# Scatters of dispatched tokens spread over seven batches, the combine of expert rows moved to ScalarE and GpSimd, and register loads placed behind a step's first products

## The chip, the cores and the metric

The kernel runs on one core of a Trainium2 chip. A core has a matrix engine (TensorE, PE in the rows, with PEld for its weight loads), a vector engine (VectorE, DVE), a scalar engine (ScalarE, ACT), a general engine (GpSimd, POOL), and SyncE (SP), which here issues most transfers. Each engine follows its own queue of instructions in program order, and semaphores hold them together. The metric is the device time of one execution in microseconds (us).

## The reference: what is computed

Two transformer blocks on 16 sequences of 256 tokens with 128 features, all fp32, each with gates and shifts made from a conditioning vector.

```python
# block 0
h = _layernorm(x) * (1 + ca) + sa
x = x + ga * _L0_attn_ref(h, ...)          # 8 heads, windowed: stage 1
h = _layernorm(x) * (1 + cb) + sb
x = x + gb * _L0_ffn_ref(h, ...)           # 16-head causal attention (stage 2), then 8 experts, top 2
# inside _L0_ffn_ref, behind its attention:
topv, topi = jax.lax.top_k(probs, 2)
o = silu(flat @ Wg[e]) * (flat @ Wu[e]) @ Wd[e]
moe_out = sum over the token's two experts of w * o
out = jnp.clip(residual + moe_out, -100.0, 100.0)
# block 1
x = x + ga * _L1_attn_ref(h, ...)          # 16 heads, no mask: stage 3
x = x + gb * _L1_ffn_ref(h, ...)           # 8 experts with a capacity, top 1
```

## The kernel before

**Stages.** Three attention stages follow one another, each over 16 batches (one batch is one sequence: 2 blocks of 128 tokens). `CFGS[0]`, `[1]` and `[2]` are stages 1, 2 and 3. Between stages 2 and 3 stand the dispatched experts of block 0: 36 steps, each on two tiles of 128 slots. Behind stage 3 come the experts of block 1.

**A stage.** `run` gives each engine a `start`, then `segment(c, b, r)` for batch 0, a loop of three rounds of four batches (RING = 4), the last three batches written out, and `finish`. A segment walks over the heads (h = 0 to 15). For batch b it computes the exponentials and the products with the values; for b+1 the row maxima (`row_max`, L1813 on VectorE, of scores that TensorE made at L2012); for b+2 the preparation (statistics, norm, projections, rope); for b-1 the rest (turn, output projection, routing logits). The names of `order(c)` say at which head each of these pieces stands. An engine's queue in a segment is thus fixed by this table.

**Routing and scatter.** In stage 2, `FIRST_ROUTES` gives the (batch, head) places at which pieces of the top-2 routing run: softmax pieces, ranks by a product with triangular ones, and positions in the slot table. `TURNS` lists which token blocks a turn covers. Turn 0 covers 24 of 32 blocks in batches 13 and 14, turn 1 four more in batch 15, turn 2 the last four behind the stage. GpSimd then writes each block's rows into the slot table with two indirect DMAs (`scatter0`, L707), one per choice; `scatter0_beside` places them in batches 14 and 15, one block per head.

**Experts.** In a step TensorE makes the up products (`up`, L1172), the down products of two steps before (`down`, L1195), turns rows (L1163) and activations (L1183). Both `up` and `down` first read the experts of their two tiles into registers (`value_load`).

**Combine.** In stage 3 the rows that the experts made are gathered by GpSimd (`gather_pair`, L737, four indirect DMAs a batch, for batch b+3 at the start of segment b) into `y_pair` (in the rows `ht_all`, whose memory it shares). VectorE's `combine` (L1082 to L1100) weights the two rows of each token, adds them to the residual, clips, multiplies by the gate and adds to `x_all`. It stands at head 0 of segment b for batch b+2, ahead of that batch's statistics (L1693 to L1700).

## Time and profile before

| what | us |
|---|---|
| median of three runs (1830.39 to 1840.39) | 1836.8 |
| the profiled execution, its own time | 1841.53 |
| its span, from the first to the last instruction | 1839.4 |
| stage 2 and the end of its routing, 348 to 930 | 582 |
| dispatched experts, 970 to 1106 | 136 |
| stage 3, 1106 to 1700 | 594 |
| TensorE busy, of the span | 1386.7 (75%) |
| VectorE busy | 877.7 (48%) |
| ScalarE busy | 667.4 (36%) |
| GpSimd busy | 511.1 (28%) |

Times within the execution are counted from the start of the span. The granted clock is TensorE's, as a share of full speed; over the whole span it is 0.855. Busy shares are averages over stages with different limits, so the rows below look at single stages. "Issue" as a releaser means that the engine waited for nothing that the profile shows; "remote" or "another core or an unknown queue" that the semaphore it waited for came from a place that the profile does not name.

### The profile page before, as it was taken

The numbers are of one execution on the slowest core, as the hardware profiler recorded it, in microseconds if no ns is written. First come the engines' busy times: TensorE is split into PE (matmuls) and PEld (weight loads), VectorE is DVE, ScalarE is ACT, GpSimd is POOL, SyncE is SP. The second block draws the span as 40 slices with busy tenths as digits, with TensorE's granted clock in tenths as the row PEclk, the third lists the DMA queues.
The fourth block names the chain that finished last, engine by engine and source line by source line (L and its number), as shares of the span: only waits on it lengthen the run. The fifth ranks groups of instructions, "written<-read, shape, count | busy, mean of one in ns | idle before, by whom it ended". The sixth has DMA issues, their size and how long they took to land.

```text
span 1839.4 us, 30693 instructions
## 1 busy us (share of the span) xinstructions
PE 1386.7 (75%) x9474; PEld 919.2 (50%) x9474; DVE 877.7 (48%) x2337; ACT 667.4 (36%) x1503; POOL 511.1 (28%) x768
## 2 busy tenths in 40 slices
PE   4899999688989888974428985677787777783670
PEld 2677767466666666653215553344344344441450
DVE  2555555255555545561134444566556666653013
ACT  1344444334444444531213431334334344351220
POOL 1222222222222222226410005233234233216115
PEclk9899999789999999976659995688679788895795
DMA  7121212000000000001022221000000000201323
GB/s 256 31 109 72 107 71 74 12 6 7 4 9 4 7 6 1 1 2 48 32 61 76 69 58 42 8 11 21 13 11 21 13 11 21 51 1 36 99 79 84
DMA packets 71922, 75.75 MB, mean 41 GB/s; under 512 B 9488, under 2 KB 53808, under 8 KB 71376
## 3 DMA queue, kind: packets, MB, share of 16 engines
q1 hardware_dynamic: 65616, 61.14, 10.6%
q0 software_dynamic: 6144, 12.60, 2.4%
q8 instruction: 84, 1.38, 0.3%
q14 instruction: 78, 0.64, 0.1%
HBM read 37.46 MB, written 36.24 MB: 40 GB/s over the span
## 4 chain that ended last, share of the span: by engine, by line
PE 55%; DVE 14%; issue 10%; POOL 10%; ACT 4%; another core or an unknown queue 3%; DMA 1%; SPq 1%; DVEq 1%; ACTq 0%; POOLq 0%
PE ps_out L2092 10%; PE ps_max L2012 5%; PE ps_work L1949 4%; DVE row_max L1813 4%; PE ps_four L1172 4%; PE ps_four L2038 3%; PE ps_max L2002 2%; PE ps_four L1924 2%; PE ps_four L2002 2%; PE ps_four L1929 2%; PE ps_max L1195 2%; PE ps_max L1264 2%; PE ps_four L1949 2%; PE ps_four L1255 2%
## 5 line engine op out<-in xcount | busy, mean ns | idle before, releaser
L1813 DVE TENSOR_REDUCE row_max<-ps_max 128x3 f32<-128x384 f32 (+1 forms) x640 | 370.6, 604 | 160.2 <-PE ps_max L2012 142.0
L1651 ACT ACTIVATE attn_f<-ps_four 128x384 f32<-128x384 f32 (+1 forms) x640 | 329.9, 532 | 284.3 <-PE ps_four L2038 252.7
L2012 PE MATMUL ps_max<-k_st,q_st 24*128 24x256 f32 (+2 forms) x1280 | 280.1, 359 | 84.0 <-DVE row_max L1813 76.2
L2092 PE MATMUL ps_out<-attn_f,v_all 128*9 128x256 f32 (+3 forms) x2560 | 327.1, 382 | 4.7 <-issue 3.9
L2012 PEld LDWEIGHTS ps_max<-k_st,q_st 128*128 128x128 f32 (+1 forms) x1280 | 188.3, 214 | 153.8 <-DVE row_max L1813 86.3
L2038 PE MATMUL ps_four<-q_st,k_st 26*128 26x256 f32 (+2 forms) x1280 | 250.3, 336 | 4.2 <-issue 4.0
L2038 PEld LDWEIGHTS ps_four<-q_st,k_st 128*128 128x128 f32 (+1 forms) x1280 | 177.9, 210 | 4.1 <-ACT attn_f L1651 2.2
L2092 PEld LDWEIGHTS ps_out<-attn_f,v_all 128*9 128x9 f32 (+1 forms) x2560 | 102.8, 95 | 144.6 <-issue 45.4
L2002 PE MATMUL ps_max<-masks,ident_bf 128*128 128x256 bf16 (+1 forms) x384 | 120.5, 314 | 40.3 <-DVE row_max L1813 30.9
L2002 PE MATMUL ps_four<-masks,ident_bf 128*128 128x256 bf16 (+1 forms) x384 | 119.5, 311 | 24.5 <-ACT attn_f L1651 12.6
L1439 POOL TENSOR_TENSOR split<-rope_ab 128x256 fp32r<-128x256 f32 (+1 forms) x80 | 57.7, 721 | 264.9 <-DVE rope_ab L1731 264.8
L1410 POOL TENSOR_TENSOR var_eps<-mean_var,var_eps 128x2 f32<-128x2 f32 x48 | 9.3, 194 | 431.8 <-DVE mean_var L1700 431.7
L1949 PE MATMUL ps_work<-split,select 128*128 128x256 f32 (+2 forms) x576 | 106.9, 309 | 4.2 <-ACT k_st L1579 1.8
L1949 PEld LDWEIGHTS ps_work<-split,select 128*128 128x128 f32 (+2 forms) x576 | 82.1, 199 | 15.9 <-ACT k_st L1579 8.4
L1172 PE MATMUL ps_four<-wgu,h_both 128*128 x144 | 73.5, 634 | 13.9 <-ACT h_both L783 13.4
L2002 PEld LDWEIGHTS ps_max<-masks,ident_bf 128*128 128x128 bf16 x384 | 40.4, 105 | 80.6 <-DVE row_max L1813 49.7
L707 POOL DMA_INDIRECT slots_dram<-ht_all,pair_put x64 | 61.8, 966 | 53.8 <-issue 42.0
L1824 DVE TENSOR_TENSOR max_t<-ps_four,max_t 16x256 fp32r<-16x256 f32 (+1 forms) x48 | 19.8, 413 | 114.9 <-ACT max_t L1623 106.7
L1059 DVE SCALAR_TENSOR_TENSOR ht_all<-ht_all,ps_four 128x512 f32<-128x512 f32 x36 | 24.7, 687 | 91.8 <-ACT ht_all L789 91.8
L737 POOL DMA_INDIRECT ht_all<-y_dram,get_now x64 | 62.0, 969 | 18.1 <-issue 17.9
L1831 DVE TENSOR_TENSOR q_st<-q_st,ps_four 128x512 fp32r<-128x512 f32 x48 | 33.0, 687 | 66.7 <-PE ps_four L2117 52.2
L2002 PEld LDWEIGHTS ps_four<-masks,ident_bf 128*128 128x128 bf16 x384 | 37.9, 99 | 51.9 <-DVE q_st L1831 14.3
(274 smaller groups left out, 2231.1 us busy)
## 6 DMA issues: line engine op xcount, KB each, us to landing
slots_dram<-attn_f SPq DMA_DIRECT2D x80, 256.0 KB, 3.1
h_tok<-slots_dram SPq DMA_DIRECT2D x72, 64.0 KB, 1.8
y_dram<-y_tok SPq DMA_DIRECT2D x36, 128.0 KB, 1.8
wd<-in_L_ffn_W SPq DMA_DIRECT2D x16, 256.0 KB, 2.8
mod<-mod_dram SPq DMA_DIRECT2D x16, 192.0 KB
x_all<-in_L_attn_x SPq DMA_DIRECT2D x8, 256.0 KB, 6.8
gates_all<-in_select SPq DMA_DIRECT2D x2, 1024.0 KB, 8.3
mod<-mod_dram SPq DMA_DIRECT2D x16, 128.0 KB
```

What stands on the lines that cost most here:

```text
L707: nc.gpsimd.indirect_dma_start(slots0_dram[:], bass.IndirectOffsetOnAxis(ap=pair_put[:, n, k:k + 1], axis=0), hn_all[:, k, :], None).then_ ...
L737: nc.gpsimd.indirect_dma_start(y_pair[:, r, n, k, :], None, y0_dram[:], bass.IndirectOffsetOnAxis(ap=get_now[:, r, n, k:k + 1], axis=0)).t ...
L1172: last = nc.tensor.matmul(gu_banks[s % 2][:, t, :], x_t[:, s % 2, t * P:(t + 1) * P], wgu[:, :, bass.ds(experts[t], 1), :].rearrange("p i ...
L1195: last = nc.tensor.matmul(ps_max[:, 1, at:at + D], act_t[:, s % 2, c, t, :], wd[:, bass.ds(experts[t], 1), c, :].rearrange("p o d -> p (o ...
L1439: nc.gpsimd.tensor_tensor(split[0:m, i, 0, :], rope_a[0:m, i, :], rope_b[0:m, i, :], ALU.add)
L1651: nc.scalar.activation(probs[:, h % 4, 0:w], ps_exp[:, h % 3, 0:w], ACT.Exp, scale=c.scale).then_inc(exp_done, 1)
L1813: nc.vector.tensor_reduce(row_max[:, r2, 0:blocks, h], src, AX_X, ALU.max).then_inc(max_done, 1)
L1949: last = nc.tensor.matmul(bank[:, g * S:(g + 1) * S], select[0:rows, 2 * i + part, 2 * (j % 2) + g, :], split[0:rows, i, part, :], start=( ...
L2002: nc.tensor.matmul(bank[:, 0:3 * P].rearrange("p (n m) -> p n m", n=3)[:, blocks, :], ident_bf[:], masks[:, side, blocks, :], start=True, ...
L2012: ins = nc.tensor.matmul(bank[:, at:at + keys.stop], q_st[rows, r, g, k * P:(k + 1) * P], k_st[rows, r, c.k_group(h), keys], start=not c.c ...
L2038: ins = nc.tensor.matmul(bank[:, k * S:(k + 1) * S - first], k_st[rows, r, c.k_group(h), k * P:(k + 1) * P], q_st[rows, r, g, first:S], st ...
L2092: last = nc.tensor.matmul(ps_out[base:base + c.hd + 1, at + first:at + S], v_tok[c.index][:, r, kb, h // (c.heads // c.kv), :], probs[:, h ...
```

## The change

Four edits. First, stage 2 has one loop round less, so batches 9 to 15 are written out; the 24-block turn is split into 16 blocks (batches 9 and 10) and 8 blocks (batches 13 and 14), and the turns are renumbered. Second, the scatters go to fixed heads of batches 10 to 15 by a table `SCATTERS`. Third, in stage 3 ScalarE weights the gathered rows (`scale_pair`, head 6), GpSimd adds them (`combine_pair`, head 8), VectorE clips (`clip_pair`, head 11) and GpSimd gates and adds to `x_all` (`gate_pair`, head 13), for batch b+3 in segment b; batch 2's old combine moves to the stage's start, and the statistics wait for the last addition. Fourth, the register loads of `up` of the next step and of `down` are made together, behind the up products.

```diff
             segment(c, 0, 0)
-            with eng.Fori(0, (NB - RING) // RING) as g:
+            rounds = 2 if c.index == 1 else 3
+            with eng.Fori(0, rounds) as g:
                 for r in range(RING):
                     segment(c, g * RING + (1 + r), (1 + r) % RING)
-            for b in range(NB - RING + 1, NB):
+            for b in range(rounds * RING + 1, NB):
                 segment(c, b, b % RING)
...
-        TURNS = ((0, 0, 24, 12), (0, 24, SOON, NB - 2), (0, SOON, NB * BLK, NB),
+        TURNS = ((0, 0, 16, 8), (0, 16, 24, 12), (0, 24, SOON, NB - 2), (0, SOON, NB * BLK, NB),
                  (1, 0, SOON, NB + NB - 2), (1, SOON, NB * BLK, 2 * NB))
+        LAST0, SOON1, LAST1 = 3, 4, 5
...
-        FIRST_ROUTES = {"best": ((13, 2), (15, 2)), "exp": ((13, 3), (15, 3)), "first": ((13, 4), (15, 4)),
-                        "second": ((13, 7), (15, 6)), "rank_mm": ((13, 15), (15, 8)), "rank": ((14, 0), (15, 10))}
+        FIRST_ROUTES = {"best": ((9, 2), (13, 2), (15, 2)), "exp": ((9, 3), (13, 3), (15, 3)),
+                        "first": ((9, 4), (13, 4), (15, 4)), "second": ((9, 7), (13, 7), (15, 6)),
+                        "rank_mm": ((9, 15), (13, 15), (15, 8)), "rank": ((10, 0), (14, 0), (15, 10))}
+        SCATTERS = {2 + 4 * k: k for k in range(16)}
+        SCATTERS.update({66 + 3 * k: 16 + k for k in range(8)})
+        SCATTERS.update({92 + k: 24 + k for k in range(4)})
...
-            at = (b - 14) * 16 + h - 2
-            if at == 0:
+            at = (b - 10) * 16 + h
+            if at == 2:
                 pool.wait_ge(zero_store, 16 * (8 + ZEROED))
-                may_scatter0(pool, 0)
-            if 0 <= at < 24:
-                scatter0(pool, at)
-            if b == 15 and h >= 12:
-                if h == 12:
-                    may_scatter0(pool, 1)
-                scatter0(pool, 24 + h - 12)
+            for turn, first in enumerate((2, 66, 92)):
+                if at == first:
+                    may_scatter0(pool, turn)
+            if at in SCATTERS:
+                scatter0(pool, SCATTERS[at])
...
+        def combine_pair(pool, b, r):
+
+            pool.wait_ge(scaled, b - 2)
+            nc.gpsimd.tensor_tensor(y_sum, y_pair[:, r, 0], y_pair[:, r, 1], ALU.add).then_inc(comb_add, 1)
+            pool.wait_ge(comb_add, b - 2)
+            nc.gpsimd.tensor_tensor(y_sum, y_sum, res_all[:, bass.ds(b * BLK, BLK), :], ALU.add).then_inc(comb_both, 1)
+
+        def gate_pair(pool, b, r):
+
+            xs = x_all[:, bass.ds(b * BLK, BLK), :]
+            pool.wait_ge(comb_clip, b + 1)
+            nc.gpsimd.tensor_tensor(y_sum, y_sum, gates_all[:, bass.ds(b, 1), :].to_broadcast([P, BLK, D]), ALU.mult
+                                    ).then_inc(comb_gated, 1)
+            pool.wait_ge(comb_gated, b + 1)
+            nc.gpsimd.tensor_tensor(xs, xs, y_sum, ALU.add).then_inc(comb_done, 1)
+
...
+        def scale_pair(act, b, r):
+
+            r2 = r % 2
+            act.wait_ge(pair_load[r], 16 * (b - r) + 64)
+            nc.scalar.copy(w_now[:, r2], pair_w[:, :, bass.ds(b * BLK, BLK)]).then_inc(w_copied, 1)
+            act.wait_ge(w_copied, b + 1)
+            for n in range(2):
+                for k in range(BLK):
+                    last = nc.scalar.activation(y_pair[:, r, n, k, :], y_pair[:, r, n, k, :], ACT.Identity,
+                                                scale=w_now[:, r2, n, k:k + 1])
+            last.then_inc(scaled, 1)
...
+        def clip_pair(dve, b):
+
+            dve.wait_ge(comb_both, b + 1)
+            nc.vector.tensor_scalar(y_sum, y_sum, CLIP, -CLIP, ALU.min, ALU.max).then_inc(comb_clip, 1)
...
+            def experts_of(s):
+                return [pe.value_load(tile_ids[0:1, 1, 2 * s + t:2 * s + t + 1], min_val=0, max_val=E0 - 1)
+                        for t in range(2)]
+
+            def up(s, experts):
...
+            for_up, for_down = experts_of(0), None
             for s in range(STEPS + 2):
                 if s < STEPS:
-                    up(s)
+                    up(s, for_up)
+                ready = for_down
+                if s + 1 < STEPS:
+                    for_up = experts_of(s + 1)
+                if 0 < s <= STEPS:
+                    for_down = experts_of(s - 1)
                 if s > 1:
-                    down(s - 2)
+                    down(s - 2, ready)
...
+                    if h == 8 and c.index == 2 and (not isinstance(b, int) or b + 3 < NB):
+                        combine_pair(pool, b + 3, (r + 3) % RING)
+                    if h == 13 and c.index == 2 and (not isinstance(b, int) or b + 3 < NB):
+                        gate_pair(pool, b + 3, (r + 3) % RING)
...
+                    if h == 6 and c.index == 2 and (not isinstance(b, int) or b + 3 < NB):
+                        scale_pair(act, b + 3, (r + 3) % RING)
...
                     if lead:
+                        dve.wait_ge(comb_done, b + 1)
...
+                if c.index == 2:
+                    combine(dve, 2, 2)
...
-                    if c.index == 2 and h == 0 and flags(b)[1]:
-                        combine(dve, b + 2, (r + 2) % RING)
...
+                    if h == 11 and c.index == 2 and (not isinstance(b, int) or b + 3 < NB):
+                        clip_pair(dve, b + 3)
```

**GpSimd, end of stage 2.** The next rows are GpSimd's queue before, from the routing norm in batch 13 (L1460, L1467, once a batch) to the end of the stage; L707 is the scatter.

```order
218 L1460 TENSOR_TENSOR var_eps_rt<-ssq_rt,eps 128x2
219 L1467 TENSOR_TENSOR rstd_rt<-var_eps_rt,half_neg 128x2
220 L707 DMA slots_dram<-ht_all,pair_put 36864x128 x12
221 L1460 TENSOR_TENSOR var_eps_rt<-ssq_rt,eps 128x2
222 L1467 TENSOR_TENSOR rstd_rt<-var_eps_rt,half_neg 128x2
223 L707 DMA slots_dram<-ht_all,pair_put 36864x128 x32
224 L1460 TENSOR_TENSOR var_eps_rt<-ssq_rt,eps 128x2
225 L1467 TENSOR_TENSOR rstd_rt<-var_eps_rt,half_neg 128x2
226 L707 DMA slots_dram<-ht_all,pair_put 36864x128 x12
227 L1460 TENSOR_TENSOR var_eps_rt<-ssq_rt,eps 128x2
228 L1467 TENSOR_TENSOR rstd_rt<-var_eps_rt,half_neg 128x2
229 L707 DMA slots_dram<-ht_all,pair_put 36864x128 x8
```

After the change the same queue, first in batch 10 (L1472 is the prep's norm, L1483 to L1487 the rope, L1504 and L1511 the routing norm, L715 the scatter):

```order
224 L1472 TENSOR_TENSOR rrms<-ssq_eps,half_neg 128x2
225 L715 DMA slots_dram<-ht_all,pair_put 36864x128 x2
226 L1483 TENSOR_TENSOR split<-rope_ab 128x256
227 L1484 TENSOR_TENSOR rope_ab<-rope_ab 128x256
228 L1487 TENSOR_TENSOR split<-rope_ab,split 128x256
229 L1483 TENSOR_TENSOR split<-rope_ab 32x256
230 L1484 TENSOR_TENSOR rope_ab<-rope_ab 32x256
231 L1487 TENSOR_TENSOR split<-rope_ab,split 32x256
232 L715 DMA slots_dram<-ht_all,pair_put 36864x128 x2
233 L1504 TENSOR_TENSOR var_eps_rt<-ssq_rt,eps 128x2
234 L1511 TENSOR_TENSOR rstd_rt<-var_eps_rt,half_neg 128x2
235 L715 DMA slots_dram<-ht_all,pair_put 36864x128 x4
```

and then its end, from the second pair in batch 13 on:

```order
280 L715 DMA slots_dram<-ht_all,pair_put 36864x128 x2
281 L1504 TENSOR_TENSOR var_eps_rt<-ssq_rt,eps 128x2
282 L1511 TENSOR_TENSOR rstd_rt<-var_eps_rt,half_neg 128x2
283 L715 DMA slots_dram<-ht_all,pair_put 36864x128 x8
284 L1504 TENSOR_TENSOR var_eps_rt<-ssq_rt,eps 128x2
285 L1511 TENSOR_TENSOR rstd_rt<-var_eps_rt,half_neg 128x2
286 L715 DMA slots_dram<-ht_all,pair_put 36864x128 x12
287 L1504 TENSOR_TENSOR var_eps_rt<-ssq_rt,eps 128x2
288 L1511 TENSOR_TENSOR rstd_rt<-var_eps_rt,half_neg 128x2
289 L715 DMA slots_dram<-ht_all,pair_put 36864x128 x8
290 L1504 TENSOR_TENSOR var_eps_rt<-ssq_rt,eps 128x2
291 L1511 TENSOR_TENSOR rstd_rt<-var_eps_rt,half_neg 128x2
```

The runs of 12, 32 and 12 have become runs of 2, 2 and 4 in each of batches 10 to 13 (the last 4 of batch 13 and the first 4 of batch 14 read as one row of 8, with the wait for the second turn's ranks inside it), then 12 and 8.

**VectorE, head of a batch in stage 3.** Before, behind the first two maxima of the batch, the combine (L1082 to L1100; its end is shown, with the register work of the batch number) stands ahead of the statistics (L1693 and after).

```order
1104 L1086 ISA
1105 L1086 SCALAR_TENSOR_TENSOR ht_all<-ht_all,w_now,res_all 128x128
1106 L1086 ISA
1107 L1086 SCALAR_TENSOR_TENSOR ht_all<-ht_all,w_now,res_all 128x128
1108 L1091 SCALAR_TENSOR_TENSOR ht_all<-ht_all,w_now 128x128 x2
1109 L1095 TENSOR_SCALAR ht_all<-ht_all 128x256
1110 L1097 ISA
1111 L1097 TENSOR_TENSOR ht_all<-ht_all,gates_all 128x256
1112 L1100 REGISTER_ALU
1113 L1100 TENSOR_TENSOR x_all<-x_all,ht_all 128x256
1114 L1693 COPY var_eps<-eps 128x1
1115 L1695 BN_STATS stats<-x_all 128x6
```

After, at the end of one batch (L1115 is the clip, L1864 the maximum, L1875 and L1882 the placing of the maxima):

```order
1083 L1864 TENSOR_REDUCE row_max<-ps_max 128x2 x6
1084 L1115 TENSOR_SCALAR ht_all<-ht_all 128x256
1085 L1864 TENSOR_REDUCE row_max<-ps_max 128x2 x2
1086 L1875 TENSOR_TENSOR max_t<-ps_four,max_t 16x256
1087 L1882 TENSOR_TENSOR q_st<-q_st,ps_four 128x512
1088 L1882 TENSOR_TENSOR q_st<-q_st,ps_work 128x512
```

and, behind the loop's return, at the head of the next (L1744 and L1746 are the statistics):

```order
1092 L1864 TENSOR_REDUCE row_max<-ps_max 128x2
1093 L1859 REGISTER_ALU
1094 L1864 TENSOR_REDUCE row_max<-ps_max 128x2
1095 L1743 REGISTER_ALU
1096 L1744 COPY var_eps<-eps 128x1
1097 L1746 ISA
1098 L1746 BN_STATS stats<-x_all 128x6
```

The combine is gone from the head of the batch; the clip alone is left, two maxima from the end of the batch before. What left VectorE stands on GpSimd behind the routing norm (L1508, L1511): the two additions (L769, L771), the product and addition of the gate (L777, L780), and only then the next gather (L738 to L743).

```order
355 L1510 REGISTER_ALU
356 L1511 TENSOR_TENSOR rstd_rt<-var_eps_rt,half_neg 128x2
357 L768 REGISTER_ALU
358 L769 TENSOR_TENSOR ht_all<-ht_all 128x256
359 L771 ISA
360 L771 TENSOR_TENSOR ht_all<-ht_all,res_all 128x256
361 L1515 TENSOR_TENSOR attn_f<-attn_f,mod 128x256
362 L776 REGISTER_ALU
363 L777 ISA
364 L777 TENSOR_TENSOR ht_all<-ht_all,gates_all 128x256
365 L780 REGISTER_ALU
366 L780 TENSOR_TENSOR x_all<-x_all,ht_all 128x256
```

**TensorE, one step of the experts.** Before, two loads (TENSOR_LOAD with its register work, ISA) stand ahead of the up products (L1172) and two ahead of the down products (L1195).

```order
1838 L1167 TENSOR_LOAD tile_ids
1839 L1167 ISA x2
1840 L1167 TENSOR_LOAD tile_ids
1841 L1167 ISA x2
1842 L1172 ISA
1843 L1172 MATMUL ps_four<-wgu,h_both 128x512
1844 L1172 ISA
1845 L1172 MATMUL ps_four<-wgu,h_both 128x512
1846 L1188 TENSOR_LOAD tile_ids
1847 L1188 ISA x2
1848 L1188 TENSOR_LOAD tile_ids
1849 L1188 ISA x2
```

After, four stand between them (L1212 up, L1205 loads, L1233 down).

```order
2363 L1212 ISA
2364 L1212 MATMUL ps_four<-wgu,h_both 128x512
2365 L1212 ISA
2366 L1212 MATMUL ps_four<-wgu,h_both 128x512
2367 L1205 TENSOR_LOAD tile_ids
2368 L1205 ISA x2
2369 L1205 TENSOR_LOAD tile_ids
2370 L1205 ISA x2
2371 L1205 TENSOR_LOAD tile_ids
2372 L1205 ISA x2
2373 L1205 TENSOR_LOAD tile_ids
2374 L1205 ISA x2
```

The next up products now follow the turns with no load between.

## Rows read from the trace of the kernel before

**Rows 1.** Windows: length, busy us (instructions) of each engine, granted clock, DMA.

```profile
749.70:778.20 28.50, 26.01 (x216) 18.64 (x215) 15.87 (x42) 13.70 (x37) 7.62 (x13) 1.00 0.01 2
778.20:816.60 38.40, 31.86 (x219) 22.77 (x218) 22.38 (x63) 14.07 (x38) 7.88 (x13) 0.82 0.00 0
816.60:875.70 59.10, 28.19 (x190) 19.46 (x188) 17.58 (x51) 10.86 (x27) 35.83 (x39) 0.70 0.12 40
875.70:919.50 43.80, 20.01 (x146) 12.61 (x146) 7.82 (x45) 9.55 (x28) 20.02 (x22) 0.66 0.10 32
...
1180.00:1640.00 460.00, 353.19 (x2569) 195.46 (x2567) 280.60 (x725) 195.64 (x405) 146.99 (x228) 0.82 0.07 18
1358.80:1372.50 13.70, 9.70 (x56) 4.36 (x50) 7.96 (x24) 3.43 (x7) 0.92 (x2) 0.50 0.00 1
```

**Rows 2.** Timeline of GpSimd at stage 2's end: start, duration, instruction, idle before.

```profile
824.79 1.19 POOL L707 DMA_INDIRECT slots_dram<-ht_all,pair_put  x1 [23.32 <-issue]
...
845.20 1.04 POOL L707 DMA_INDIRECT slots_dram<-ht_all,pair_put  x1 [0.19 <-issue]
...
884.42 0.96 POOL L707 DMA_INDIRECT slots_dram<-ht_all,pair_put  x1 [0.30 <-issue]
...
902.36 1.04 POOL L707 DMA_INDIRECT slots_dram<-ht_all,pair_put  x1 [0.19 <-issue]
```

**Rows 3.** The chain at stage 2's end: start, us, what.

```profile
831.60 3.29 another core or an unknown queue
...
836.90 5.07 another core or an unknown queue
...
853.12 9.22 another core or an unknown queue
862.47 8.29 another core or an unknown queue
...
871.27 18.42 another core or an unknown queue
...
905.50 4.01 another core or an unknown queue
...
910.47 9.00 another core or an unknown queue
```

**Rows 4.** Experts, 970 to 1106: waits (us, times, longest); register loads (ns, first, last).

```profile
PE ps_four L1172 <- ACT h_both L783: 12.1, 32, 0.6
...
PEld ps_max L1195 <- issue: 20.4, 35, 1.6
...
L1188 PEldq TENSOR_LOAD <-tile_ids x70: 295/298/564, 971.3 to 1102.1; - x70
```

**Rows 5.** Stage 3: a group, a wait (1180 to 1640), timeline of a batch's head.

```profile
L1454 POOL TENSOR_TENSOR x_all<-x_all,y_tok 128x256 f32 (+1 forms) x14 | 10.2, 729 | 16.5 <-DVE y_tok L1765 16.5
...
PE ps_max L2012 <- DVE row_max L1813: 70.1, 62, 4.0
...
1361.96 0.16 DVE L1082 COPY w_now<-pair_w 128x4 f32 x1
...
1365.01 0.43 DVE L1100 TENSOR_TENSOR x_all<-x_all,ht_all 128x256 f32 x1
...
1366.99 0.58 PE L2012 MATMUL ps_max<-k_st,q_st 24*128 24x256 f32 x2 [2.89 <-DVE row_max L1813]
```

**Rows 6.** Timeline of ScalarE in that batch; one VectorE line (min/median/max ns).

```profile
1380.61 0.37 ACT L1570 COPY v_all<-ps_four 128x256 f32<-128x256 f32 x1 [3.44 <-PE ps_four L1939]
...
1391.23 0.17 ACT L1613 COPY logits<-ps_work 128x16 f32 x1 [1.91 <-PE ps_work L1989]
...
L1771 DVE TENSOR_SCALAR res_all<-y_tok x16: 293/508/612, 436.7 to 925.0; 128x256 f32 x12, 128x256 f32<-128x256 f32 x4
```

**Rows 7.** Waits of TensorE, 778 to 830 and 530 to 541: us, times, longest.

```profile
PE ps_max L2002 <- DVE row_max L1813: 9.7, 5, 4.3
...
PE ps_max L2002 <- issue: 3.7, 1, 3.7
```

More of the change, by code:

```diff
@@ L420, in adaln_two_layers @@
         w_copied = sem("w_copied")
+        scaled = sem("scaled")
+        comb_add = sem("comb_add")
         comb_first = sem("comb_first")
@@ L934, in rank_bank @@
             n = (hi - lo) * 8
-            bank = work[bank_of(CFGS[1], "place0")] if turn == 0 else ps_max[:, 0, :]
+            bank = work[bank_of(CFGS[1], "place0")] if turn < 2 else ps_max[:, 0, :]
             return [bank[:, i * n:(i + 1) * n].rearrange("p (k e) -> p k e", e=8) for i in range(2)]
@@ L1052, in dve_moe @@
             for part in (dve_best, dve_first, dve_second, dve_pair_rank):
-                part(dve, 2)
+                part(dve, LAST0)
             dve_tiles(dve)
@@ L1164, in turn_rows @@
                 last.then_inc(slots_mm, 1)
-            def up(s):
-                experts = [pe.value_load(tile_ids[0:1, 1, 2 * s + t:2 * s + t + 1], min_val=0, max_val=E0 - 1)
-                           for t in range(2)]
+            def experts_of(s):
+                return [pe.value_load(tile_ids[0:1, 1, 2 * s + t:2 * s + t + 1], min_val=0, max_val=E0 - 1)
+                        for t in range(2)]
+            def up(s, experts):
                 pe.wait_ge(x_t_out, s + 1)
@@ L1185, in turn_act, with down @@
                 last.then_inc(act_t_mm, 1)
-            def down(s):
-                experts = [pe.value_load(tile_ids[0:1, 1, 2 * s + t:2 * s + t + 1], min_val=0, max_val=E0 - 1)
-                           for t in range(2)]
+            def down(s, experts):
                 pe.wait_ge(act_t_out, s + 1)
@@ L1219, in pe_pair_rank @@
             pe.wait_ge(rt_onehot, turn + 1)
-            if turn == 0:
-                pe.wait_ge(place_done, 2 * (CFGS[1].first + 14) + 1)
+            if turn < 2:
+                pe.wait_ge(place_done, 2 * (CFGS[1].first + (10, 14)[turn]) + 1)
             else:
@@ L2181, in segment @@
                 n = n_of(c, b)
-                steps = tracked({bank_of(c, "place0"): (rank_read, 1) if c.index == 1 and is_batch(b, 14) else
-                                 (place_done, 2 * n + 1),
+                steps = tracked({bank_of(c, "place0"): (rank_read, (b - 6) // 4) if c.index == 1 and (is_batch(b, 10) or is_batch(b, 14))
+                                 else (place_done, 2 * n + 1),
                                  bank_of(c, "place1"): (place_done, 2 * n + 2)})
```

29 lines of the change are left out of this document (14 added, 15 removed).

## The prediction, made before the changed kernel ran

> **What bounds the kernel now.** I read the page first (TensorE is busy for 75% of the span, the next engine for 48%), then a table of windows by stage, then, in each stage that the change touches, the chain and the waits, and last the timeline of one batch. The reader is to see three different limits.
>
> In the second attention stage (16 batches) TensorE is the bound while nothing disturbs it: a middle batch takes 28.5 us with 26.01 of them busy at full clock. Batch 13 holds the first routing turn and takes 38.4. Batches 14 and 15 hold the scatters of dispatched tokens and take 59.1 and 43.8, with fewer products than a middle batch and a granted clock of 0.70 and 0.66 [rows 1]. GpSimd issues an indirect DMA every 1.26 us there, 0.96 of work and 0.30 between two. A run of 12 starts at 824.79 and so lasts to 839.9, the run of 32 goes from 845.20 to 885.4, a second run of 12 from 902.36 to 917.4 [rows 2]. In exactly these stretches the chain that ends last is seven pieces of "another core or an unknown queue", 57.3 us together: 8.4 in the first run, 35.9 in the run of 32 and just behind it, 13.0 in the second run of 12 [rows 3]. So results reach the next engine late while GpSimd issues indirect DMAs, and TensorE waits. In each run the first of these pieces starts 3 to 8 us after the run does, so some four DMAs go by almost freely.
>
> In the dispatched experts a step takes 3.8 us: 35 pairs of register loads lie between 971.3 and 1102.1. The largest hole in the array's work is 12.1 us before the up products in 32 steps, 0.38 each; before the down products the weight loads wait 20.4 us in 35 steps, 0.58 each, for "issue", that is for nothing but the sequencer [rows 4].
>
> In the third attention stage a batch takes 32.9 us (460 us hold 14 passes of a GpSimd line that runs once a batch). VectorE combines a batch's expert rows in one block from 1361.96 to 1365.44 at the head of the batch, the maxima stand behind it, and TensorE then waits 2.89 us for a maximum; all waits of this kind sum to 70.1 us in 460 [rows 5]. Around that place the granted clock is 0.50, the lower of the two levels (1.2 of 2.4 GHz), for 13.7 us with 9.70 busy [rows 1].
>
> **The change, part by part.** The sum is made against the profiled execution, 1841.5 us, of which the span is 1839.4. The median shown is 1836.8, 4.7 less, so the forecast is given against the median in the end.
>
> *Scatters.* Before, 56 DMAs stood in runs of 12, 32 and 12, and 8 more behind the stage. Now batches 10 to 13 carry runs of 2, 2 and 4, batch 14 a run of 4 behind the wait for the second turn's ranks and one of 12, batch 15 one of 8; the last 8 stay. With the first four of a run free, the 57.3 us of before lie on 8 + 28 + 8 = 44 DMAs, 1.3 us each. The runs of 12 and 8 have 8 + 4 = 12 such DMAs: 16 us. That removes 41. A run of four is not quite free: after the four gathers of a batch in the third stage, ScalarE starts its logits copy 1.91 us after the engine fell idle [rows 6], far longer than the four products of eight columns that it waits for. I take 1.5 us for each of the five runs of 4, so 7 us back. The bounds: 0 back and 41 gained; or all 56 cost the same wherever they stand, 57.3 / 56 = 1.0 each, and nothing is gained.
>
> *Routing turns.* One turn of 24 blocks becomes a turn of 16 (batches 9 and 10) and one of 8 (batches 13 and 14), with the same instructions twice on narrower tiles. Now a turn costs 38.4 less 28.5 in batch 13 and a wait of 4.3 in batch 14 [rows 1, 7], 14 us. If the time followed width alone the extra would be 0; if it did not follow it at all, 14. I take 5, as short VectorE operations keep a part that does not shrink (the 4-column copy still takes 0.16, the 256-column product 0.43 [rows 5]). In batch 10 the first scatter waits for the ranks with the next rope products queued behind it on GpSimd; that is the same VectorE time seen twice, so I add nothing.
>
> *Loop.* Two rounds in place of three remove one return of the loop, at which TensorE's sequencer shows 3.7 us [rows 7]: 4 less. Stage two in sum: -41 + 7 + 5 - 4 = -33, bounds -45 and +10.
>
> *Combine off VectorE.* Thirteen of fourteen blocks leave VectorE; one moves to the stage's opening. What is taken off the path is the 2.89 us wait, not the 3.5 of the block: 13 x 2.9 = 38. The clock: with the hole gone the low stretch should shorten. 9.70 us of work at the low level would take 4.85 at the full one, so 0 to 4.85 a batch. The other waits in that stretch stay, so I take 1.4, or 18. What comes in: ScalarE gets a copy and four 128x128 activations behind head 6. A copy of 128x256 takes 0.37 and one of 128x16 0.17 [rows 6], so these five cost 0.85 to 1.7, and ScalarE stands idle there for 3.44 (to 1380.61). Without that cover they would be paid in each of 13 batches, 11 to 22. GpSimd gets four operations of 0.73 [rows 5], 2.9 a batch, and is busy only for 147 of 460 us [rows 1]. Its routing norm product behind the two additions comes later by up to 1.5, for which there is a cover, as the logits products stand some 5 us further. The four gathers now wait behind the gate product and land some 4 us later, still half a batch ahead of the scale that needs them. VectorE keeps a 0.3 us clip. VectorE and GpSimd slow each other: one and the same VectorE line takes 293 to 612 ns, 508 in the median [rows 6]; I take one such hit of 0.3 in each of 13 batches, 4 us. Sum: -38 - 18 + 4 = -52. Bounds: -38 + 13 x 2.9 (every added GpSimd operation in the way of VectorE) = 0, and -38 - 63 = -101.
>
> On that last price a page speaks against the change. The Trainium skill ("SBUF — State Buffer", section "Who interferes with whom") says that VectorE and GpSimd share one pair of ports as an exclusive lock, which a VectorE instruction takes when both inputs lie in SBUF or in a two-port mode, and that the other engine then stands still for the whole instruction. The trace agrees in kind: the spread of that line, 0.3 us, fits it. By the rule taken to its end each of the four GpSimd operations blocks VectorE once, which is rival 5.
>
> *Register loads.* Four loads now stand between a step's up products and its down products, where two stood before each. Nothing is removed: still four a step. Both places show weight loads that wait for "issue", so the sequencer has no slack in a step, and a step's length is its own sum, wherever the loads stand: 0. This holds if it runs far enough ahead: it must have handed over 8 down products, 6 turns and the next 4 up products by the time the array is half through them. Bounds: the 0.38 hole goes in 36 steps, -14; or a second pair of loads stands bare before the down products, at least two loads of 0.298 less the 0.38 hole, 0.2 a step, at most 1.9 (half a step) less that, 1.5: +8 to +55. The Trainium skill's page "Advanced Engine Details and Errata", section "Engine Queue Depths", gives TensorE 64 entries; these 18 products with their weight loads are 36, so by that page the first of the two losses does not arise.
>
> Together: -33 - 52 + 0 = -85, so 1756 in the terms of the profiled execution and 1752 against the median.
>
> **Rivals.** (1) *The loads were the hole.* The array's gap before the up products vanishes and nothing comes in its place: -14, 1738. For it: the hole is there in 32 steps. Against: the sequencer is late at both places. (2) *The loads pile up.* The down products come a second pair later, +27 (between the bounds): 1779. For it: a weight load whose row number is not yet in a register cannot start; against: down products are queued while the array works on up's. (3) *Each scatter costs the same anywhere.* Then the 32 that moved into batches 10 to 13 take their price with them and the 34 us are not gained: 1752 + 34 = 1786. For it: the loss is 0.7 to 1.1 a DMA in all three runs; against: the first pieces start several DMAs into a run. (4) *Full recovery of the clock.* -63 in place of -18: 1707. For it: the low level begins near the hole; against: waits of 0.3 to 1.1 us remain in the rest of the batch. (5) *VectorE stands still for every added GpSimd operation.* Then 2.9 us a batch come in, the hole is as long as before and the clock gains nothing: stage three gives 0, 1804. For it: that line's 612 beside 293 ns; against: its median is no full 0.73 longer, and most VectorE time is maxima that read one tile from PSUM. (6) *The split combine arrives late.* This is the one on the slower side. The next batch's statistics now wait for a chain ScalarE, GpSimd, VectorE, GpSimd, and behind that wait VectorE's queue holds the maxima. The last link stands at head 13 of 16, 3/16 of 32.9 = 6.2 us before the next batch. Each us beyond that is paid 13 times and the hole is back in another place. From 85 / 13 = 6.5 us of lateness on, the kernel is slower than before; at 8, 1752 + 104 = 1856. For it: two VectorE hand-offs lie in the middle of that chain. Against: the chain's own work is 1.7 + 1.5 + 0.3 + 1.5 = 5 us, and it begins 9 heads (18 us) before it is needed.
>
> **How the numbers follow.** Forecast 0.48; rival 1 0.13; rival 2 0.08; rival 3 0.12; rival 4 0.08; rival 5 0.04; rival 6 0.07, of which 0.05 slower. The likeliest case gives 1752, its own range 1730 to 1775. The range 1706 to 1797 takes in rivals 1 to 4 with their sizes and leaves out 5 and 6 and the outer ends. A measurement of this kernel tells about 0.5%, 9 us, from no change: slower by more 0.05, within 0.04 (the rest of rival 6, and rivals 3 and 5 together), faster 0.91.
>
> **What would show it.** Right, if batches 14 and 15 take some 65 us together in place of 103, their chain holds about 16 us of unknown queue in place of 57, and batches 10 to 12 stay within 2 us of 28.5; if the wait of TensorE for the maximum at the head of a third-stage batch falls from 2.9 to under 1 and a batch takes about 29; if a step of the experts still takes 3.8. Wrong, if batches 10 to 13 swell by over 5 each, if VectorE's statistics wait for the last GpSimd addition, if VectorE's own durations grow by more than 1 us a batch, or if the hole before the down products exceeds the one that went.

## The result and the profile after

The changed kernel takes 1757.4 us (median of ten runs, 1745.3 to 1770.6) where the kernel before takes 1838.6 (ten runs, 1830.4 to 1846.1): a ratio of 0.956, with an interval of 0.9523 to 0.9597. It is faster by 81 us; 85 were forecast, 1752 against a median of 1836.8. The profiled execution took 1754.4 us with a span of 1752.4, 87 us less than that of before.

Where these 87 us lie, from marks that both traces have: up to stage 2, 2 us more (335.5 in place of 333.6); from there to the first up product of the experts 47 us less (912.4 in place of 957.8); from the first to the last up product 2 more; to the head of stage 3, 2 more; stage 3 from its first placed maxima to its last 46 less (1115.8 to 1556.4, before 1156.7 to 1643.3); behind it nothing.

First the windows of the changed kernel, with the columns of [rows 1] and to be read against them: batches 9, 10, 11, 13, 14 and the end of stage 2, then 13 batches of stage 3, and under it the same 13 batches of before.

```profile
657.30:693.40 36.10, 30.57 (x217) 21.71 (x217) 21.25 (x63) 14.07 (x38) 7.67 (x13) 0.86 0.01 4
693.40:727.10 33.70, 28.46 (x221) 20.19 (x220) 19.84 (x63) 13.92 (x37) 15.70 (x21) 0.90 0.05 17
727.10:756.90 29.80, 26.57 (x220) 19.08 (x218) 15.90 (x43) 13.75 (x37) 15.58 (x21) 1.00 0.06 19
786.60:820.90 34.30, 28.02 (x221) 20.20 (x220) 19.99 (x63) 13.77 (x38) 15.57 (x21) 0.95 0.05 17
820.90:853.90 33.00, 22.48 (x188) 15.77 (x188) 15.18 (x47) 10.80 (x27) 16.40 (x18) 0.87 0.10 33
853.90:873.50 19.60, 18.05 (x146) 11.58 (x146) 7.83 (x46) 10.57 (x28) 3.11 (x5) 0.87 0.02 5
1141.40:1534.50 393.10, 316.03 (x2392) 179.17 (x2392) 242.84 (x598) 199.87 (x437) 179.87 (x271) 0.89 0.07 20
```

```profile
1188.10:1621.20 433.10, 332.86 (x2398) 185.18 (x2392) 264.05 (x689) 181.84 (x377) 143.66 (x222) 0.82 0.07 18
```

Batch 11, with eight scatters in runs of 2, 2 and 4, takes 29.8 us, 0.9 more than a batch with none. Batches 14 and 15 together take 52.6, before 102.9. In the chain from batch 9 to the end of the stage the pieces of an unknown queue are these three, 11.4 us, where [rows 3] had 57.3. The first lies in batch 13 at the end of a run of four, the other two in batch 14 at the run of 12:

```profile
812.76 2.88 another core or an unknown queue
...
844.00 4.97 another core or an unknown queue
849.68 3.52 another core or an unknown queue
```

In stage 3 the same products keep TensorE busy for 316 us in place of 333, with the clock at 0.89 in place of 0.82; the other 23 of 40 us are waits. TensorE's waits in these 13 batches, after and before:

```profile
PE ps_max L2065 <- DVE row_max L1864: 52.8, 55, 2.5
```

```profile
PE ps_max L2012 <- DVE row_max L1813: 68.9, 60, 4.0
...
PE ps_work L2117 <- ACT logits L1613: 8.5, 10, 1.0
```

So the wait for a maximum fell by 16 us only, not by 38, and the one for the logits, 8.5, went; the other waits grew by 1.4. The timeline of the head of a batch shows why:

```profile
1292.28 0.95 POOL L743 DMA_INDIRECT ht_all<-y_dram,get_now  x1 [0.30 <-issue]
...
1293.46 0.28 PE L2065 MATMUL ps_max<-k_st,q_st 24*128 24x256 f32 x2
...
1293.53 0.95 POOL L743 DMA_INDIRECT ht_all<-y_dram,get_now  x1 [0.30 <-issue]
1295.45 1.29 DVE L1864 TENSOR_REDUCE row_max<-ps_max 128x2 f32<-128x512 f32 x2 [2.26 <-remote]
...
1296.20 0.79 PE L2065 MATMUL ps_max<-k_st,q_st 24*128 24x256 f32 x2 [2.45 <-DVE row_max L1864]
```

The products end at 1293.74; the maximum begins 1.7 us later, 1 us after the last of four gathers was issued. Before, those gathers were done 2.6 us ahead of the next batch's head, at 1392.7:

```profile
1385.32 1.04 POOL L737 DMA_INDIRECT ht_all<-y_dram,get_now  x1 [0.16 <-issue]
...
1389.17 0.94 POOL L737 DMA_INDIRECT ht_all<-y_dram,get_now  x1 [0.30 <-issue]
```

Now they wait for the gate and run across the head of the next batch, and the hole there is 2.45 us long, with nothing of the combine in it.

In the experts the waits of TensorE, and then the windows of the changed kernel and of before, in the middle of the steps (18 products a step):

```profile
PE ps_max L1233 <- issue: 10.9, 26, 0.6
```

```profile
940.00:1040.00 100.00, 89.11 (x456) 56.13 (x455) 43.04 (x76) 41.13 (x76) 0.00 (x0) 1.00 0.24 69
```

```profile
990.00:1090.00 100.00, 90.45 (x457) 57.93 (x455) 43.74 (x77) 41.23 (x77) 0.00 (x0) 1.00 0.23 67
```

The hole before the up products [rows 4] is gone and one of 0.42 stands before the down products: 25.3 steps in 100 us, before 25.4.

Last, VectorE beside GpSimd in stage 3 (columns: busy us, mean ns, then idle): the two lines of the routing norm that now run while GpSimd adds, after and before.

```profile
L1848 DVE TENSOR_SCALAR attn_f<-x_all,mean_var_rt,rstd_rt 128x128 f32 (+1 forms) x28 | 13.2, 511 | 0.0
...
L1853 DVE TENSOR_TENSOR attn_f<-attn_f,mod 128x256 f32<-128x256 f32 x14 | 11.0, 784 | 0.5
```

```profile
L1797 DVE TENSOR_SCALAR attn_f<-x_all,mean_var_rt,rstd_rt 128x128 f32 (+1 forms) x28 | 8.4, 342 | 0.0
...
L1802 DVE TENSOR_TENSOR attn_f<-attn_f,mod 128x256 f32<-128x256 f32 x14 | 6.0, 425 | 0.5
```

They take 9.8 us more in these 14 batches, 0.70 each; all of it lies in the 12 passes beside which GpSimd adds (0.82 each). There the product L1853 takes 835 to 849 ns, in the two passes with nothing beside it 424 and 427. GpSimd's two additions (L769, L771) take 0.72 and 0.75 us in the mean, so what is slowed is VectorE. TensorE's waits in the 13 batches above name neither line.

### The profile page after: what moved, and what is told of

It is laid out like the page before. It is cut to its first block, busy times and chain, and to the rows that moved or that the text cites. A ratio compares the mean times of both kernels' runs of the same rounds, so it can differ in the third digit from the quotient of the medians.

```text
span 1752.4 us, 30440 instructions
## 1 busy us (share of the span) xinstructions
PE 1361.6 (78%) x9476; PEld 905.7 (52%) x9476; DVE 860.9 (49%) x2283; ACT 688.5 (39%) x1569; POOL 550.5 (31%) x820
## 4 chain that ended last, share of the span: by engine, by line
PE 57%; DVE 14%; POOL 10%; issue 10%; ACT 3%; another core or an unknown queue 2%; DMA 2%; SPq 1%; DVEq 0%; POOLq 0%; ACTq 0%
PE ps_out L2145 10%; PE ps_max L2065 6%; DVE row_max L1864 5%; PE ps_work L2002 4%; PE ps_four L1212 3%; PE ps_four L2091 3%; PE ps_max L2055 2%; PE ps_four L2055 2%; PE ps_max L1233 2%; PE ps_four L1977 2%; PE ps_four L1982 2%; PE ps_four L2002 2%; PE ps_max L1308 2%; PE ps_four L1299 2%
## 5 line engine op out<-in xcount | busy, mean ns | idle before, releaser
L1864 DVE TENSOR_REDUCE row_max<-ps_max 128x3 f32<-128x384 f32 (+1 forms) x640 | 370.2, 604 | 147.5 <-PE ps_max L2065 122.4
L2065 PE MATMUL ps_max<-k_st,q_st 24*128 24x256 f32 (+2 forms) x1280 | 275.4, 352 | 72.8 <-DVE row_max L1864 57.8
L2145 PE MATMUL ps_out<-attn_f,v_all 128*9 128x256 f32 (+3 forms) x2560 | 316.3, 372 | 0.8 <-ACT attn_f L1689 0.8
L2065 PEld LDWEIGHTS ps_max<-k_st,q_st 128*128 128x128 f32 (+1 forms) x1280 | 184.4, 208 | 135.5 <-DVE row_max L1864 67.8
L2091 PE MATMUL ps_four<-q_st,k_st 26*128 26x256 f32 (+2 forms) x1280 | 244.5, 329 | 0.2 <-ACT attn_f L1699 0.2
L2091 PEld LDWEIGHTS ps_four<-q_st,k_st 128*128 128x128 f32 (+1 forms) x1280 | 173.8, 204 | 3.9 <-ACT attn_f L1699 2.0
L1483 POOL TENSOR_TENSOR split<-rope_ab 128x256 fp32r<-128x256 f32 (+1 forms) x80 | 57.8, 722 | 246.7 <-DVE rope_ab L1782 246.7
L1875 DVE TENSOR_TENSOR max_t<-ps_four,max_t 16x256 fp32r<-16x256 f32 (+1 forms) x48 | 19.8, 413 | 116.9 <-ACT max_t L1671 113.0
L715 POOL DMA_INDIRECT slots_dram<-ht_all,pair_put x64 | 62.7, 980 | 43.1 <-DVE pair_put L1006 26.1
L1212 PE MATMUL ps_four<-wgu,h_both 128*128 x144 | 71.8, 623 | 1.0 <-ACT h_both L805 1.0
L743 POOL DMA_INDIRECT ht_all<-y_dram,get_now x64 | 62.4, 975 | 18.0 <-issue 17.9
L1689 ACT COPY attn_f<-ps_out 128x512 f32<-128x512 f32 x80 | 47.6, 595 | 36.7 <-PE ps_out L2145 36.7
L1487 POOL TENSOR_TENSOR split<-rope_ab,split 128x256 fp32r<-128x256 f32 (+1 forms) x80 | 58.0, 725 | 6.3
```

What stands on the lines that cost most here:

```text
L715: nc.gpsimd.indirect_dma_start(slots0_dram[:], bass.IndirectOffsetOnAxis(ap=pair_put[:, n, k:k + 1], axis=0), hn_all[:, k, :], None).then_ ...
L743: nc.gpsimd.indirect_dma_start(y_pair[:, r, n, k, :], None, y0_dram[:], bass.IndirectOffsetOnAxis(ap=get_now[:, r, n, k:k + 1], axis=0)).t ...
L1212: last = nc.tensor.matmul(gu_banks[s % 2][:, t, :], x_t[:, s % 2, t * P:(t + 1) * P], wgu[:, :, bass.ds(experts[t], 1), :].rearrange("p i ...
L1483: nc.gpsimd.tensor_tensor(split[0:m, i, 0, :], rope_a[0:m, i, :], rope_b[0:m, i, :], ALU.add)
L1487: nc.gpsimd.tensor_tensor(split[0:m, i, 1, :], rope_a[0:m, i, :], split[0:m, i, 0, :].bitcast(F32), ALU.subtract).then_inc(lo_done, 1)
L1864: nc.vector.tensor_reduce(row_max[:, r2, 0:blocks, h], src, AX_X, ALU.max).then_inc(max_done, 1)
```

## The experiments

Ratios are to the kernel before, run on the same chip. Against the changed kernel's 0.956, 0.01 is 18 us.

**Each part by itself.** Three kernels, each the kernel before with one part: routing turns, loop and scatters; the combine; the register loads. Their diffs are the pieces of the diff above.

> The kernel before with the routing turns, the loop round and the scatters of the change alone; combine and register loads as before. Theory: the parts are independent and this one carries what the trace of the whole change shows in the second stage, about -47 us (ratio 0.974); the third stage stays at 33 us a batch and the experts' step at 3.9. Rival: part of those 47 us belongs to another part (the end of the stage also waits for the tables that the experts need), then it gives -30 or less. A second rival, each scatter costing the same wherever it stands, would give 0.

> The kernel before with only the combine moved to ScalarE and GpSimd. Theory: the third stage falls from 487 to 441 us and its opening grows by 2 to 3, so about -44 us (ratio 0.976), with the hole at the head of a batch still 2.5 us long and put down to a late hand-over and no longer to VectorE. Rival: the gain needs the rest of the change (a stage reached earlier, other gathers), then below -30. The prediction's own reading, a hole below 1 us, would give -52 or more.

> The kernel before with only the register loads moved behind the up products. Theory: the sequencer's own sum sets the step, so the hole moves from before the up products to before the down products and a step goes from 3.90 to 3.94 us: +2 us in all, nothing that the timing can show (ratio 1.00). Rival: the moved loads give back the 0.38 us hole, -14 us (ratio 0.992).

Measured: 0.9796 [0.9759, 0.9833], so -37 us; 0.9792 [0.9753, 0.9832], so -38; 1.0005 [0.9988, 1.0023], so +1. Together -75 or so beside -81 for the whole: the parts are independent within their intervals. The scatters gave 37 by time and 47 in the two traces compared above, which is neither the -47 expected nor the rival's -30. The traced execution of before was a heavy one there: in the two other kernels here that leave routing and scatters alone, batch 14 took 53.5 and 47.9 us, not 59.1, and the unknown queue 45 and 46. The late pieces differ by some 10 us from run to run. So does stage 3: with its code unchanged it took 487 us in the trace of before and 477 in that of the register loads alone, so the 46 us read above are uncertain by as much.

**The scatters back in their runs, with the new turns.**

```diff
-        SCATTERS = {2 + 4 * k: k for k in range(16)}
-        SCATTERS.update({66 + 3 * k: 16 + k for k in range(8)})
+        SCATTERS = {66 + k: k for k in range(24)}
...
-            for turn, first in enumerate((2, 66, 92)):
+            for turn, first in enumerate((66, 66, 92)):
```

> The changed kernel with its new routing turns and loop, but with the scatters where they stood before: runs of 12, 32 and 12 in batches 14 and 15. Theory: the gain of the second stage is the scatters' alone, so against the changed kernel +35 to +45 us (about 1795), and the turn split and the loop round cancel. Rival: a part of the gain comes from the shorter routing in batches 13 and 14; then less than +25.

Measured: 1798.7 us, 0.9795 [0.9764, 0.9827], 43 us above the changed kernel and level with the combine alone (0.9792). The unknown queue is back with 51.3 us in seven pieces, the longest

```profile
865.37 21.97 another core or an unknown queue
```

So the gain of stage 2 is the scatters' placing, and the turns and the loop round cancel within the intervals.

**The same scatters of batches 10 to 13 in runs of eight.**

```diff
-        SCATTERS = {2 + 4 * k: k for k in range(16)}
+        SCATTERS = {10 + 16 * (k // 4) + k % 4: k for k in range(16)}
```

> The changed kernel with the eight scatters of each of batches 10 to 13 in one run (heads 10 to 13) in place of runs of 2, 2 and 4. Same number of DMAs, same batches. Theory of the prediction: the first four of a run are nearly free and each further one costs 1.3 us, so 4 x 5.2 = 21 less the 1 us a batch that they cost now: +15 to +20 us against the changed kernel, and batches 11 and 12 go from 29.7 to about 34. Rival: what costs is the number of DMAs in a batch, not the run; then nothing changes. Second rival: only runs far longer than 8 do harm; below +5.

Measured: 1780.7 us, 0.9686 [0.9647, 0.9726], 23 us above. Batch 11 then reads

```profile
732.30:768.20 35.90, 29.49 (x220) 21.08 (x218) 16.09 (x43) 13.81 (x37) 15.42 (x21) 0.88 0.05 16
```

Six us more than the 29.8 with the same eight DMAs in 2, 2 and 4, and VectorE waits once for 8.8 us, where the longest wait was 4.6. The number of DMAs in a batch is not what costs. A run of eight costs 7.0 us over a quiet batch of 28.9, where 5.2 were reckoned; of the six us here, 2.9 are products at the lower clock. The 23 us in all lie above the 15 to 20 expected, within the interval. The edit also moves four of the eight away from heads 2 and 6; a cost of the place by itself is not excluded by this run.

**The gathers moved.** First all four behind the next statistics, then two of them:

```diff
-                if c.index == 2 and (not isinstance(b, int) or b + 3 < NB):
-                    gather_pair(pool, b + 3, (r + 3) % RING)
                 for h, (_, before, behind) in enumerate(slots(c, *flags(b))):
                     walk(c, b, r, post, prep, maxima, before + behind)
+                    if h == 0 and c.index == 2 and (not isinstance(b, int) or b + 3 < NB):
+                        gather_pair(pool, b + 3, (r + 3) % RING)
```

> The changed kernel with a batch's four gathers moved from the end of the batch before (behind the gate) to behind the batch's statistics on GpSimd, where it is idle for 7 us. Theory: the 2.5 us hole at the head of a third-stage batch is made by the four indirect DMAs that GpSimd issues just then, which make the results of TensorE arrive late; with them gone from there it falls below 1 us, the low-clock stretch shortens, and a batch goes from 30.0 to about 28 (-20 to -30 us against the changed kernel, ratio to before about 0.94), unless the same lateness comes up in heads 2 to 5, where it would be seen as a wait of the same 2 to 3 us. Rival: the hole is made by the maxima and the statistics that follow, whatever GpSimd does; then it stays at 2.5 and the time does not change.

> The changed kernel with two of a batch's four gathers left at the end of the batch before and two moved behind the statistics. With all four moved, the hole at the head of a batch went, but the clock stayed low longer and the time did not change. Theory: runs of two do no harm at either place, so the hole also goes here (the wait for the maximum below 1 us); the time is then again that of the changed kernel within 5 us, because the chain of short waits at the head, not the hole, holds the clock low. Rival: the hand-over is late behind any gather at the head; then the hole is still 1 to 2.5 us.

Measured: 0.9555 [0.9512, 0.9598], 1752.2 us, no gain where 20 to 30 us had been expected, and 0.9491 [0.9456, 0.9526], 1740.9 us, 13 below the changed kernel. In both the hole is gone: the longest wait for a maximum in the 13 batches is now 1.1 us. With all four moved, that wait and the window of the 13 batches read:

```profile
PE ps_max L2065 <- DVE row_max L1864: 39.7, 56, 1.1
...
1140.20:1533.10 392.90, 325.23 (x2392) 183.34 (x2392) 243.00 (x598) 199.29 (x437) 183.70 (x276) 0.87 0.08 21
```

The 13 us less of this wait (39.7 in place of 52.8) did not come back as time: the same 2392 products kept TensorE busy for 325 us in place of 316, with the clock at 0.87 in place of 0.89, and the 13 batches took 392.9 us in place of 393.1. Two neighbouring batches with the gathers in twos, the same 184 products in each:

```profile
1166.00:1192.50 26.50, 21.75 (x184) 12.59 (x184) 18.72 (x46) 15.44 (x34) 14.72 (x22) 1.00 0.06 19
1192.50:1222.70 30.20, 25.96 (x184) 14.67 (x184) 18.90 (x46) 15.44 (x34) 14.71 (x22) 0.83 0.05 16
```

At full clock throughout a batch takes 26.5 us; where the clock falls to its lower level (1.2 GHz) behind the waits of 0.8 and 0.5 us that are left at the head, it takes 30.2. The batch that keeps the full clock has the same two waits. With all four moved, seven batches of 13 were of the second kind. I expected the twos to equal the changed kernel too; in their traced execution six batches of 13 kept the full clock. Why one does and the next does not, with the same waits, stays open.

**Half of the bytes a gather.**

```diff
-                    nc.gpsimd.indirect_dma_start(y_pair[:, r, n, k, :], None, y0_dram[:],
+                    nc.gpsimd.indirect_dma_start(y_pair[:, r, n, k, 0:64], None, y0_dram[:].rearrange("s (h d) -> (s h) d", h=2),
```

> The changed kernel with each gather of the third stage moving half of the bytes: 64 columns a row in place of 128 (read at half the row's place, so the experts' part of the output is another). Same number of DMAs, rows and places. Theory: the hand-over is late because GpSimd issues the DMAs, so the hole of 2.5 us at the head of a batch stays within 0.3. Rival: the moved data is what stands in the way; then the hole shrinks towards half.

One run, 1755.6 us; as the gathers bring half of the experts' columns, its output is another. The gathers moved 1.3 MB where full rows move 2.6 (from 1200 to 1500 us). The waits of 13 batches are what they are with full rows (52.8, 55 times):

```profile
PE ps_max L2065 <- DVE row_max L1864: 52.6, 55, 2.5
```

So it is not the moved bytes that stand in the way. What remains is the issue on GpSimd, or what each row costs whatever its size; these two were not told apart.

**Half of the register loads.**

```diff
-            for_up, for_down = experts_of(0), None
+            experts = {0: experts_of(0)}
...
-                    up(s, for_up)
-                ready = for_down
+                    up(s, experts[s])
                 if s + 1 < STEPS:
-                    for_up = experts_of(s + 1)
-                if 0 < s <= STEPS:
-                    for_down = experts_of(s - 1)
+                    experts[s + 1] = experts_of(s + 1)
                 if s > 1:
-                    down(s - 2, ready)
+                    down(s - 2, experts.pop(s - 2))
```

> The changed kernel in which a step loads its two expert numbers once and keeps them for its down products two steps later: two register loads a step in place of four, the same products. Theory: TensorE's sequencer is what sets the 3.9 us of a step, so with half of the loads the 0.4 us hole closes and a step falls to the array's own 3.55, about -12 us in all. Rival: the hole comes from something that the products wait for (the activations, the bank of the down products); then a step stays at 3.9 and the time does not change.

Measured: 1727.0 us, 0.9415 [0.9381, 0.945], 27 us below the changed kernel, where 12 had been expected. TensorE now has no hole at all:

```profile
930.00:1020.00 90.00, 90.00 (x495) 63.39 (x493) 47.45 (x84) 44.70 (x83) 0.00 (x0) 1.00 0.29 82
```

27.5 steps in 90 us, 3.27 each in place of 3.95. The sequencer was the bound, and by more than the hole showed: two loads fewer gave 0.68 us a step, 24 us from the first up product to the last. Of the 0.68, 0.43 are idle time; the other 0.25 were shown as busy (3.52 us of each step in the changed kernel, 3.27 now). The remaining 3 us are within the interval.

**Both, and both with the second turn's scatters paced.** The gathers in twos with half of the loads, and then

```diff
             if at in SCATTERS:
+                if 66 <= at < 92:
+                    pool.wait_ge(exp_done, HEADS_BEFORE[1] + 160 + at)
                 scatter0(pool, SCATTERS[at])
```

> The changed kernel with one pair of register loads a step and the gathers in twos. If the two are independent, their ratios multiply: 0.956 for the change, times 0.985 (loads_half against it), times 0.993 (gather_twos against it), 0.935 or about 1717 us. Rival: of the 27 us that loads_half gave, 22 lie in the experts' steps (3.93 to 3.26) and some 8 in a third stage that happened to keep its clock; then the two overlap and the ratio is 0.938 to 0.941.

> As the run both, and the eight blocks of the second turn (16 DMAs in batches 14 and 15) wait for the exponentials of the head beside which they stand, so that the run of 12 becomes pairs some 6 us apart. Theory: lateness comes from the run, so the late hand-overs of 5.0 and 3.5 us in the run of 12 go and the kernel is 5 to 9 us faster than both. Rival: the waits push the last scatters behind the ranks of the last turn and the end of the stage comes as late as before; then the two are equal within 3 us.

Measured: 1725.6 us, 0.9385 [0.9349, 0.942], and 1713.2 us, 0.9329 [0.9301, 0.9358]. The first is at the rival, not at the product of the two: stage 3 took 432 us in the traced execution with half of the loads and with both, so beside the loads the twos gave nothing that the intervals show. In the last two traced executions no batch kept the full clock throughout. The second takes batch 14 to 27.1 us, from 35.3 in the run of both:

```profile
819.70:846.80 27.10, 21.72 (x186) 15.62 (x186) 15.10 (x48) 10.54 (x27) 10.65 (x12) 0.96 0.08 26
```

The gain, 10 us by the ratios, is a little above the 5 to 9 expected. Between the two traces it is 13.8, of which batch 14 gives 8.2 and the time ahead of it, where nothing was changed, 4.7. GpSimd's runs of 4 and 12 did not become pairs throughout: they are now 2, 2, 6, 4 and 2, and in the run of six one late piece is left in the chain of batch 14:

```profile
841.74 3.34 another core or an unknown queue
```

This is the fastest version, 6.7% below the kernel before.

## Why the prediction was right or wrong

The total came closer than its terms. By the parts alone it is -37 for stage 2, -38 for stage 3 and +1 for the loads; forecast were -33, -52 and 0. The scatters gave more than was taken and the combine less. The misses work against each other, and that 81 lies as near to 85 as it does is in part luck.

*The scatters* were priced at 41 us gained and 7 given back, 34; their placing alone is worth 43. The reading held: runs of two and four cost little (0.9 us a batch with eight DMAs; I had taken 1.5 for each run of four), though one run of four left a piece of 2.9 in the chain, and a run of eight cost 7.0 us where 5.2 were reckoned. The unknown queue fell to 11.4 us where 16 were forecast, and batches 14 and 15 to 52.6 where I said some 65. *Turns*: batches 9, 10 and 13 take 7.2, 4.8 and 5.4 us over a quiet 28.9, and 0.9 in each of the last two is the scatters'; with a wait of 1.9 in batch 14 that is about 18, before 14: 4 more, where 5 were taken. Batch 10, said to stay within 2 us of 28.5, does not (33.7; 32.7 where it holds no scatter, with the scatters back in their runs): I had counted the ranks' time in the sum and forgotten it in the sign to look for. *Loop*: 4 were taken; batch 9 before was 4.8 longer than a quiet one, and no run measures the round by itself.

*The combine* is the step that failed. "What is taken off the path is the 2.89 us wait" and "The four gathers now wait behind the gate product and land some 4 us later, still half a batch ahead of the scale that needs them" stand in one paragraph, and the second undid much of the first. I asked when the gathered data is needed, and not who waits while GpSimd issues, though the first part of the same prediction had priced just that for the scatters. The term of 38 us measured 23 in all: 16 at the maxima and 8.5 at the logits, which the gathers no longer delay, less 1.4 elsewhere. The clock term, 18, measured 17 in this pair of traces, but not for its reason: it was to come with the hole gone, and the hole stayed. Its size is not firm either. TensorE's busy time in the same 13 batches is 322 to 333 us in the three traces with the old combine, and 311 to 325 in the six with the new one and the gathers at the head. The time between TensorE's products is firm, 100 to 104 and 71 to 77 us. The opening grew by some 2 with batch 2's block. Sum of the trace -44, of the part alone -38, forecast -52. The gathers in other places show the cause: with them the hole comes and goes. Two signs named in the prediction thus failed, a wait under 1 us at the head (2.45) and a batch of about 29 (30.2).

*GpSimd slows VectorE* by more than taken, 0.70 us a batch in place of 0.3, but off the path. The Trainium skill ("SBUF — State Buffer", section "Who interferes with whom") says that a VectorE instruction with two inputs in SBUF contends with a GpSimd instruction that reads SBUF. The trace agrees: the product of two SBUF tiles went from 425 to 784 ns in the mean. The line that gave the price agrees as well [rows 6]: the 13 of its 16 instances that ran beside a GpSimd operation (L1443) took 486 to 612 ns, the three with nothing beside them 293 to 295. Rival 5 was this taken to the path; it fell, since what was slowed is the routing norm, which has time.

*The register loads*: forecast 0, measured +2 us in the trace and +1 by time, between -2 and +4, which leaves no room for rivals 1 (-14) and 2 (+27). The sequencer had no slack, as read from the two places that wait for "issue"; halving the loads shows it. The 3.8 us of a step were read from the loads; by the products a step took 3.94 before and 3.95 after. The hole before the down products, 0.42, exceeds the one that went, 0.38, which the prediction had named as a sign against it; a step grew by 0.01 with it, so the sign was drawn too sharp. The same mechanism read to its end would have shown that two loads are worth 24 us, more than the 14 of rival 1's hole. The Trainium skill ("Advanced Engine Details and Errata", section "Engine Queue Depths") states 64 entries for TensorE; no run here shows a limit.

Of the rivals, 3 (the same cost anywhere) fell with the 43 us of the placing, and 6 (the split combine late) as well: the statistics wait for no GpSimd addition at the head. Rival 4's full clock is what single batches of 26.5 us show to be possible.

## What to carry to other kernels

In this kernel a long run of indirect DMAs on GpSimd delays every engine that waits for TensorE: deal them out in short runs, put longer ones where nobody waits, and when an edit moves them, price the new place as the old one. Where an engine waits for "issue", count what its sequencer does in a step; here taking loads out paid, and moving them did not. A hole closed at one place may be paid again in the clock, so read the busy time of the same products before and after.

## What the runs showed of the hardware

While GpSimd issues indirect DMAs one behind the other, results of TensorE reach VectorE and ScalarE late. The late pieces of the chains begin 3 to 8 us into a run, and the last of a run ends 1 to 5 us behind it; the longest is 22 us. VectorE's results reach TensorE in time meanwhile. Three rows of before, inside the run of 32, show both:

```profile
862.59 0.80 PE L2117 MATMUL ps_work<-max_t,max_place 128*128 128x256 f32 x2 [8.48 <-issue]
...
874.99 0.69 DVE L1831 TENSOR_TENSOR q_st<-q_st,ps_work 128x512 fp32r<-128x512 f32 x1 [9.11 <-remote]
...
875.73 0.39 PE L2002 MATMUL ps_four<-masks,ident_bf 128*128 128x256 bf16 x1 [10.96 <-DVE q_st L1831]
```

The product ends at 863.39 and VectorE, idle for 9.11 us, takes it at 874.99; TensorE starts 0.05 us after VectorE's end. In the third stage, half of the bytes in the gathers changed nothing. By which way the late results travel, no run here tells.

Two register loads fewer on TensorE's sequencer took 0.68 us off a step. A load itself shows 0.30 in the rows, its register work 0.15 and 0.02; two loads are thus 0.94 us by the rows. With them gone the array has no hole left (busy for 90.00 of 90 us), so the 0.68 need not be their whole price.
